# Attention stage: the gather ring's eight waits per stretch become one wait, at the seventh tile

## What was changed

The wait ahead of every second gather, for the step that lay there four stretches back, is taken out. In its place is one wait per stretch, ahead of the seventh tile, for all eight steps of the stretch three back. The gathers themselves, their order and the ring stay.

```diff
+        LEAD, LEAD_AT = RING - 1, 6
         rows = [sb(f"rows{k}", [P, W, RA]) for k in range(RING)]
...
             for n in range(STEPS * T):
                 w, t = divmod(n, W)
-                if w >= RING and t % T == 0:
-                    pool.wait_ge(summed, n // T - RING * SPW + 1)
+                if w >= LEAD and t == LEAD_AT:
+                    pool.wait_ge(summed, (w - LEAD + 1) * SPW)
                 nc.gpsimd.indirect_dma_start(
```

## The program it belongs to

```python
h = (x @ W).reshape(n, H, C)                       # n = 6250, H = 4, C = 64
al_src = jnp.einsum('nhc,hc->nh', h, a_src)
al_dst = jnp.einsum('nhc,hc->nh', h, a_dst)
e = jax.nn.leaky_relu(al_src[src] + al_dst[dst], 0.2)
emax = jax.ops.segment_max(e, dst, num_segments=n)  # 206250 edges, sorted by dst
ee = jnp.exp(e - emax[dst])
denom = jax.ops.segment_sum(ee, dst, num_segments=n)
alpha = ee / (denom[dst] + 1e-16)
out = jax.ops.segment_sum(h[src] * alpha[:, :, None], dst, num_segments=n)
```

## Baseline

| | |
|---|---|
| time, median of 3 | 6413.2 us (6413.03 to 6425.42) |
| profiled execution: its own time | 6418.42 us |
| profiled execution: span | 6416.6 us |
| PE busy | 3934.9 us (61%) |
| POOL busy | 3470.2 us (54%) |
| DVE busy | 3395.3 us (53%) |
| ACT busy | 2397.2 us (37%) |
| granted TensorE clock, mean | 0.761 |
| POOL, the 1708 gathers of the attention stage (L1438): busy, mean of one | 1630.0 us, 954 ns |
| first and last start of those gathers | 2895.0 and 5805.8 us |

### Profiler output for the unedited kernel

How to read it: one execution, slowest core, us unless ns; L and a number is a source line. 1 busy time by engine, 2 the same in 40 slices (tenths; PEclk the granted TensorE clock), 3 DMA queues, 4 the chain that set the end, 5 groups by cost and what they waited for, 6 DMA issues and landing times. The chain is left out here.

```text
span 6416.6 us, 76387 instructions
## 1 busy us (share of the span) xinstructions
PE 3934.9 (61%) x19857; PEld 2955.3 (46%) x19857; DVE 3395.3 (53%) x9204; ACT 2397.2 (37%) x7580; POOL 3470.2 (54%) x3623
## 2 busy tenths in 40 slices
PE   5167677767777677672555555555555555555999
PEld 3145555555555555562333333333433333434566
DVE  5444444444444444453555665566656655666344
ACT  3222222222222222231445544454545444554221
POOL 3366666666666666635555555555555555552221
PEclk9578888888888888885666666666666666666999
DMA  3545554545454455423343333343433343333331
GB/s 106 179 140 141 142 141 140 143 138 141 139 140 140 139 142 141 141 78 109 105 114 108 113 111 105 109 112 109 115 110 107 108 113 110 111 110 107 87 94 40
DMA packets 332198, 766.66 MB, mean 119 GB/s; under 512 B 73507, under 2 KB 171909, under 8 KB 331627
## 3 DMA queue, kind: packets, MB, share of 16 engines
q0 software_dynamic: 202512, 593.49, 33.8%
q1 hardware_dynamic: 129242, 168.04, 7.9%
HBM read 712.42 MB, written 58.60 MB: 120 GB/s over the span
## 5 line engine op out<-in xcount | busy, mean ns | idle before, releaser
L1438 POOL DMA_INDIRECT gat_steps_rows<-table,edges x1708 | 1630.0, 954 | 1319.2 <-PE gat_steps_sum_ps L1875 651.9
L826 POOL DMA_INDIRECT flow_rows<-table,edges x1708 | 1625.0, 951 | 1045.7 <-issue 430.4
L1875 PE MATMUL gat_steps_sum_ps<-gat_steps_rows,gat_steps_onehot 128*128 128x264 f32 x3416 | 1126.5, 485 | 267.3 <-issue 181.4
L1173 PE MATMUL flow_sum_ps<-flow_rows,flow_onehot 128*128 128x256 bf16 x5124 | 835.2, 309 | 512.5 <-issue 267.1
L1875 PEld LDWEIGHTS gat_steps_sum_ps<-gat_steps_rows,gat_steps_onehot 128*128 128x128 f32 x3416 | 767.6, 236 | 479.7 <-issue 242.0
L899 DVE TENSOR_TENSOR acc<-flow_sum_ps,acc 128x256 f32 x854 | 360.3, 422 | 1123.7 <-PE flow_sum_ps L1173 579.5
L1173 PEld LDWEIGHTS flow_sum_ps<-flow_rows,flow_onehot 128*128 128x128 bf16 x5124 | 546.5, 111 | 720.8 <-issue 369.0
L1741 ACT ACTIVATE gat_steps_rows<-gat_steps_rows 128x64 f32<-128x64 f32 x3408 | 827.3, 336 | 12.2 <-issue 12.1
L1593 DVE TENSOR_TENSOR acc<-gat_steps_sum_ps,acc 128x264 f32 x854 | 369.3, 432 | 865.2 <-remote 563.5
L1821 PE MATMUL gat_steps_lanes_ps<-ident,gat_steps_score 128*64 128x128 f32 x214 | 73.6, 447 | 987.0 <-ACT gat_steps_score L1718 777.5
L1225 PE MATMUL flow_y_ps<-flow_w,flow_hid 128*128 128x256 f32 x1568 | 509.0, 456 | 165.8 <-issue 81.4
(11 more groups left out here) (382 smaller groups left out, 5845.0 us busy)
## 6 DMA issues: line engine op xcount, KB each, us to landing
gat_steps_drow<-drow SPq DMA_DIRECT2D x107, 512.0 KB
flow_rows<-table,edges POOLq DMA_INDIRECT x1708
gat_steps_rows<-table,edges POOLq DMA_INDIRECT x1708
expert_w<-in_L_ffn_w SPq DMA_DIRECT2D x16, 1024.0 KB
table<-start_parts SPq DMA_DIRECT2D x49, 192.0 KB, 1.8
table<-flow_row SPq DMA_DIRECT2D x49, 130.0 KB
gat_steps_self_row<-table SPq DMA_DIRECT2D x49, 130.0 KB
x_first<-in_x SPq DMA_DIRECT2D x49, 128.0 KB, 2.2
```

The costliest lines, as they stand in the source:

```text
L826: nc.gpsimd.indirect_dma_start(out=rows[n % RING][:, t, :], out_offset=None, in_=g["table0"][:, :], in_offset=bass.IndirectOffsetOnAxis(ap ...
L1173: ins = t.matmul(sum_ps[i % 2][:, :], onehot[i // AHEAD % 2][:, i % AHEAD * T + u, :], rows[i % RING][:, u, part * D:(part + 1) * D], star ...
L1438: nc.gpsimd.indirect_dma_start(out=rows[w % RING][:, t, 0:RW], out_offset=None, in_=g["table1"][:, :], in_offset=bass.IndirectOffsetOnAxis ...
L1875: ins = t.matmul(sum_ps[(w * SPW + s) % BANKS][:, :], onehot[k][:, i, :], rows[r][:, i, :], start=(i == s * T), stop=(i == s * T + T - 1))
```

## Timing with the edit

The edit cost 7.0% of the run time.

| | before | after |
|---|---|---|
| time, median of 8 runs | 6413.1 us | 6857.5 us (6853.3 to 6878.8) |
| ratio | | 1.0703, 95% interval 1.0686 to 1.0721 |
| span of the profiled execution | 6416.6 us | 6862.0 us |
| granted TensorE clock, mean | 0.761 | 0.738 |
| first and last start of the attention gathers | 2895.0 and 5805.8 us | 2888.9 and 6281.1 us |

What follows compares the result with a forecast made beforehand. The prediction took PE's completion, seen late through gather traffic, and not GpSimd to bound the attention stage. A net 1.5 us on each of 107 stretches, 160 us off 6413.1 us, gave 6,253 us, range 5,950 to 6,460.

Steps and rivals of the forecast that it cites:

- GpSimd's idle time says it doesn't bound the stage: Attention stage: GpSimd waits 592.2 us for PE's sums, so something other than GpSimd sets the stage's time.
- held back by gather traffic: Stretch end: PE's completion or next instructions are delayed by gathers; ScalarE waits 738.5 us for the fade over the stage.
- The hold ends with the burst and its landing: Attention stretch: burst over 22.9 us behind the last sum's release instead of 28; up to 5 us saved, some 500 us.
- net gain of 1.5 us per stretch: Attention stage: gain counted after part of the hold moves to early PE work; 160 us over 107 stretches.
- It takes the eight waits away and makes one burst: GpSimd's gathers: 8 waits per stretch go, and one burst begins at the release of a stretch's last sum.
- It stays more than a stretch ahead of the scores: Gathers against the score chain: the burst still runs more than a stretch ahead; no time given.
- The strongest way to be slower: Score chain: small matmuls held until the burst ends, 2 us per stretch, about 6,630 us; slower by over 0.2% 0.23.
- If the hold is PE's own time, nothing changes: Attention stage: the hold is PE's own time, so time stays the same; within 0.2% had chance 0.22.

## Afterwards

### Why the prediction missed

The main cause first: while GpSimd's indirect gathers run in a burst, results of PE are seen by the other engines microseconds late, some only when the burst has ended. In the changed kernel VectorE uses the ends (a small PE result that the whole stretch depends on) 9.98 us behind their start, and 1.66 us without gathers (medians). The change joined a stretch's gathers to one unbroken burst of 16 and moved its start from the stretch's first sum to its last. Both cost, and each was measured: with one wait and an unbroken burst started at the first sum the kernel took 6690 us (ratio 1.039 to the kernel before), with the same burst started at the last sum 6858 to 6917 us (1.070 and 1.074).

**"GpSimd's idle time says it doesn't bound the stage; the stretch ends with the last sum and the fade, held back by gather traffic."** Right. (A stretch is 16 tiles of edges; its last PE result is a small factor for the accumulator, the fade.) Without gathers beyond the first four stretches the changed kernel took 5661 us, about 1,200 us less, and with memsets of the same length in their place 5668 us. So the hold comes from the gathers as DMAs and not from GpSimd being busy.

**"The hold ends with the burst and its landing, 22.9 us behind the last sum's release; if so, up to 5 us per stretch go."** This is the step that failed. The first half is right: over 94 stretches the first sum was seen 21.7 us behind the release (mean), and in two of them 1.4 and 2.9 us behind the last gather's end. But the forecast took the end of the hold for the end of the stretch. What is held is the ends (the small matmul by which PE hands VectorE the scan's values at the tiles' ends) and the first sums, on which all the rest of the stretch depends, and that rest takes 10.3 us more. A stretch is now 21.7 us until the first sum is seen and 10.3 of rest, together the 32.0 measured. So the net gain of 1.5 us per stretch, from which the 6,253 us were made, came out as a loss of 4.5. Before, a stretch whose burst stopped after 14 gathers was 17.2 us of gathers, 2.8 until the last sum was seen, and 8.3 of scan and weighing until the first sum: 28.3, where the mean of all was 27.5. The burst lay over sums whose results nobody but the add needed, and only the last few of them were held: in one stretch the signal of the sixth sum came 2.2 us behind the end of its record, that of the seventh 5.6 and that of the last 8.2.

**"It takes the eight waits away and makes one burst"**, priced at nothing. The eight waits did two things. They started the burst at the first sum, and they stopped it: of the 96 long bursts between 3200 and 5800 us of the kernel before, 39 stopped after 14 gathers and 23 after 12, since PE's late sum held GpSimd itself, and in that gap the late result came through; the last gathers then ran under the start of the score chain, and only 31 went on to 16. The waits were a feedback: lateness of PE stopped what made PE late. With one wait at the first sum, without the gap, the fade came 3.15 us behind a burst of 16 gathers, a stretch took 30.2 us and the kernel 1.039 of the time before; with a second wait added after 14 gathers a stretch took 28.1 us and the kernel 1.006. So the cause of this half is shown and not argued.

**"It stays more than a stretch ahead of the scores."** Right: with the one wait at the last sum and the full ring of four stretches the ratio was 1.074, no better than 1.070.

**"The strongest way to be slower: the small matmuls of the score chain are held until the burst ends, 2 us per stretch, 6,630 us."** In the main this is the mechanism that came, though the ends were held 8.9 us and it is the first sum that was held until the burst was over. The size was off by a factor of two (4.5 us per stretch, 6,858 us), and being slower had a chance of 0.23. The trace of the kernel before could have priced it: a burst of 20 us, 2.8 us behind it, and the sums and the exponentials that can't start before, about 10 us.

**"If the hold is PE's own time, nothing changes."** It isn't: the same matmuls for the ends, in a kernel with the gathers taken out, are used 1.66 us behind their start. Nor is it the clock, which was 0.66 in the stage before and 0.64 after; more of PE's sums ran at half clock, but VectorE's adds waited only 62.7 us in all for a sum that PE had just ended, less than the 111.9 us before.

The records of PE show nothing of the lateness: the ends have 1.11 us in the record with and without gathers, while VectorE sees them 8.97 us or 1.66 us behind their start, in one stretch of each. The Trainium skill, Perfetto Trace Analysis, section "Tensor Engine Instruction (MATMUL, LD_WEIGHTS)", says that the end of a TensorE instruction in a profile is estimated from its size and not observed; the trace agrees, with these two numbers. The Trainium skill, Perfetto Trace Analysis, section "DMA Instruction — SWDGE (GPSIMD)", says that the reported end of such a DMA is the end of descriptor generation and not of the data's movement; the trace agrees: in the changed kernel a burst's last gather ends at 4506.57, and from 4507 to 4509 the DMA share is still 0.27, all of it in the gathers' queue.

The moments at which semaphores are raised say more. Without gathers PE's signals for its small results come 0.01 us behind the ends of their records. In the changed kernel that still holds for the turn of the scores, 2.1 us into the burst; the terms of the destinations, 4.2 us into it, are signalled 5.6 us late, and the ends, 5.5 us into it, 8.9 us late (medians). And the signals of the second sum, of the carries (PE's next small matmul) and of the third sum come each within 0.15 us of the one before in 87 of 90 stretches, where without gathers the medians are 0.51 and 1.34 us. The third sum's four matmuls start over 1.48 us. So at least that sum was computed before its signal: it stood ready and was held back. For the ends and the first sum the trace doesn't part a late result from a late signal.

What stays open is why. With a quarter of the bytes the ratio was 1.075 (1.070 with all), so it isn't bandwidth, and neither is it GpSimd's activity (5668 us with memsets, 5661 without). Descriptors, their rings and the completion signals of the gathers are left, and no run parts them. The Trainium skill, DMA: Bandwidth & Descriptors, section "SWDGE vs HWDGE vs iDMA", says that GpSimd's descriptors lie in rings in SBUF; no run here shows whether that has to do with it.

### What to carry to other kernels

A wait can be worth more than it costs: before waits are merged, ask what runs in the gaps that they make and what the queue behind them does to others. When a hold is to be moved, write down what depends on the held result, since the new stretch is the hold plus all that can't start before its end. And place bursts of indirect gathers over work whose results nobody needs at once, in pieces, with a gap where a result has to come through.

### What the runs showed of the hardware

- With indirect gathers from GpSimd's queue in flight, PE's results were seen late by VectorE, ScalarE and GpSimd alike: the ends 9.98 us behind their start in the median of 94 stretches and 12.2 at most (1.66 without gathers), the first sum in one stretch 13 us behind its record's end. Results from the first 2 us of a burst came on time. Signals towards PE were quick: PE started its ends 0.17 us after VectorE's scan some 4 us into a burst.
- Late signals of PE came in order and bunched: those of three results, the last a sum whose matmuls start over 1.48 us, within 0.12 us (4542.39, 4542.45 and 4542.51).
- It goes by the gathers and not by their bytes: 64 instead of 260 columns per row (2.56 MB instead of 10.65 MB in 160 us) left the wait for the ends at 731.7 us, beside 708.8.
- A memset of 128x1300 float32 on GpSimd, back to back for 22.32 us, delayed nothing: ends seen 2.48 us behind their start in the stretch shown and 1.66 us in the median of 91.
